# Local attention one round later: attention products behind the next chunk's turns, query products behind the scores

### What is the reference?

```python
def _L2_attn_ref(x, Wq, Wk, Wv, Wu, bu):
    EMB, HEADS, K = (64, 8, 32)
    b, t, e = x.shape
    h, k = (HEADS, K)
    tp = t + k - 1
    scale = e ** 0.25
    xp = jnp.pad(x, ((0, 0), (k - 1, 0), (0, 0)))
    q = (x @ Wq.T).reshape(b, t, h, e) / scale
    kk = (xp @ Wk.T).reshape(b, tp, h, e) / scale
    v = (xp @ Wv.T).reshape(b, tp, h, e)
    idx = jnp.arange(t)[:, None] + jnp.arange(k)[None, :]
    dot = jnp.einsum('bthe,btkhe->bthk', q, kk[:, idx])
    attn = jax.nn.softmax(dot, axis=-1)
    out = jnp.einsum('bthk,btkhe->bthe', attn, v[:, idx])
    return out.reshape(b, t, h * e) @ Wu.T + bu

# in reference(): b is 8 here
t = t + _L2_attn_ref(_ln_t(t), L2_attn_Wq, L2_attn_Wk, L2_attn_Wv, L2_attn_Wu, L2_attn_bu)
```

### What was edited?

TensorE's round becomes scores i+1, queries i+2, output i-2, turns i, attention i-1. ScalarE and VectorE take the chunks in a matching order, and the taking of the probabilities of chunk i waits in addition for the attention products of chunk i-1, which read the same tile. All loops make one round more.

```diff
@@ TensorE
                 def body(i):
                     if loops(i, 1):
                         scores(i + 1)
-                    if loops(i, -1):
-                        output(i - 1)
-                    turn_probs(i)
                     if loops(i, 2):
                         query(i + 2)
-                    attend(i)
+                    if loops(i, -2):
+                        output(i - 2)
+                    if loops(i):
+                        turn_probs(i)
+                    if loops(i, -1):
+                        attend(i - 1)
...
-                for i in range(CHUNKS):
+                for i in range(CHUNKS + 1):
                     body(i)
                 output(LAST)
@@ ScalarE
                 def take_probs(i):
                     act.wait_ge(pt_ok, 2 * i + 1)
+                    if i:
+                        act.wait_ge(z_ok, i)
...
                 def body(i):
-                    take_probs(i)
+                    if loops(i, 2):
+                        take_queries(i + 2)
                     if loops(i, 1):
                         exps(i + 1)
-                    if loops(i, 2):
-                        take_queries(i + 2)
-                    take_heads(i)
+                    if loops(i, -1):
+                        take_heads(i - 1)
+                    if loops(i):
+                        take_probs(i)
...
-                for i in range(CHUNKS):
+                for i in range(CHUNKS + 1):
@@ VectorE
                 def take_probs(i):
                     dve.wait_ge(pt_ok, 2 * i + 2)
+                    if i:
+                        dve.wait_ge(z_ok, i)
...
                 def body(i):
                     if loops(i, 1):
                         largest(i + 1)
-                    if loops(i, -1):
-                        add(i - 1)
-                    if loops(i, 1):
                         shift(i + 1)
-                    take_probs(i)
                     if loops(i, 2):
                         take_queries(i + 2)
+                    if loops(i, -2):
+                        add(i - 2)
                     if loops(i, 1):
                         sums(i + 1)
+                    if loops(i):
+                        take_probs(i)
...
-                for i in range(CHUNKS):
+                for i in range(CHUNKS + 1):
                     body(i)
                 add(LAST)
```

### What did one profiled run look like?

The page is one execution under the profiler, slowest core; times in us unless marked ns, Lnnn a source line. Parts: engine busy times, 40 slices in busy tenths (PEclk is TensorE's granted clock), DMA queues, the critical chain, the costliest instruction groups (busy, mean ns, idle before and its releaser), DMA issues. The chain is left out here.

```text
span 1266.8 us, 38018 instructions
## 1 busy us (share of the span) xinstructions
PE 1154.3 (91%) x16560; PEld 865.2 (68%) x16560; DVE 764.4 (60%) x1434; ACT 630.8 (50%) x1223; POOL 247.0 (19%) x260
## 2 busy tenths in 40 slices
PE   8999997999887798899879999999999999978776
PEld 5343335877676687788666778777877889866454
DVE  2994115766765577778645656565655655566672
ACT  2997763433677555445444443444344444443351
POOL 3200001760398422222231000000100000003000
PEclk9757998998999799999979999999999999999998
DMA  5910000000000012221127300000000000042002
GB/s 115 128 17 1 1 2 1 6 2 2 2 2 1 24 47 57 52 55 44 25 65 170 74 2 2 10 10 2 2 14 6 2 2 2 2 91 45 1 1 67
DMA packets 63650, 36.48 MB, mean 29 GB/s; under 512 B 31325, under 2 KB 62109, under 8 KB 63485
## 3 DMA queue, kind: packets, MB, share of 16 engines
q1 hardware_dynamic: 63101, 32.99, 12.6%
q10 hardware_dynamic: 384, 1.07, 0.3%
HBM read 22.38 MB, written 2.21 MB: 19 GB/s over the span
## 5 line engine op out<-in xcount | busy, mean ns | idle before, releaser
L1249 PE MATMUL sp_y<-hankel,sp_ut 128*64 128x256 f16 (+1 forms) x1536 | 137.6, 272 | 0.0
L1397 DVE TENSOR_TENSOR sp_sums_lo<-sp_y,sp_sums_hi 128x512 bf16<-128x512 f32 x128 | 85.2, 687 | 43.1 <-ACT sp_sums_hi L1361 42.8
L1233 PE MATMUL sp_y<-hankel_sum,sp_ut 128*64 128x512 f16 x768 | 111.1, 382 | 0.0
L1233 PE MATMUL sp_y<-hankel,sp_ut 128*64 128x512 f16 x768 | 110.9, 381 | 0.0
L1245 PE MATMUL sp_y<-hankel,sp_late 128*64 128x258 f16 (+1 forms) x1024 | 110.3, 273 | 0.0
L1249 PEld LDWEIGHTS sp_y<-hankel,sp_ut 128*64 128x64 f16 x1536 | 96.2, 109 | 0.2
L1361 ACT CAST sp_sums_hi<-sp_y 128x512 f16<-128x512 f32 x128 | 71.7, 587 | 49.2 <-PE sp_y L1249 48.3
L1370 ACT CAST sp_sums_hi<-sp_whole 128x512 f16<-128x512 f32 x64 | 42.6, 665 | 101.6 <-DVE sp_whole L1403 101.6
L1245 PEld LDWEIGHTS sp_y<-hankel,sp_late 128*64 128x64 f16 x1024 | 71.6, 109 | 27.1 <-issue 0.2
L1314 PE MATMUL sp_o<-sp_sums_hi,mix 128*64 128x128 f16 (+2 forms) x1024 | 87.8, 272 | 1.0 <-DVE sp_sums_lo L1406 1.0
L1403 DVE TENSOR_TENSOR sp_whole<-sp_y,sp_shared 128x512 f32<-128x512 f32 x64 | 44.2, 691 | 70.6 <-PE sp_y L1249 70.6
(11 more groups left out here) (386 smaller groups left out, 2790.3 us busy)
## 6 DMA issues: line engine op xcount, KB each, us to landing
hankel<-phi_rows SPq DMA_DIRECT2D x32, 160.0 KB, 3.3
hankel_sum<-phi_rows SPq DMA_DIRECT2D x32, 128.2 KB, 3.2
win_xt<-normed SPq DMA_DIRECT2D x64, 56.0 KB, 2.4
ex_w<-in_L_ffn_weight SPq DMA_DIRECT2D x1, 2080.0 KB
m_plus<-in_L_ffn_M_phi_plus SPq DMA_DIRECT2D x2, 1024.0 KB, 13.6
m_minus<-in_L_ffn_M_phi_minus SPq DMA_DIRECT2D x2, 1024.0 KB, 16.2
sp_late<-sp_ut SPq DMA_DIRECT2D x32, 64.0 KB, 2.1
out<-x SPq DMA_DIRECT2D x8, 256.0 KB, 3.8
```

The costliest lines, as they stand in the source:

```text
L1233: mm = nc.tensor.matmul(out[HALF[a], :, :], ut[g % 2][:, hu, b, s, a, :], table[:, hf, 2 * j:2 * j + 2, lo + 1 - a:lo + 1 - a + SPAN], sta ...
L1249: mm = nc.tensor.matmul(out[HALF[a], :, P + a:SPAN], ut[g % 2][:, hu, b, s, a, :], m.hankel[:, hf, some, CORNER:CORNER + P - a], start=Fal ...
L1397: nc.vector.tensor_tensor(summed(sums_lo, b, r), by_parity(y_ps[r]), summed(sums_hi, b, r), ALU.subtract).then_inc(y_c[r], 1)
```

### How long did it take before?

| | us |
|---|---|
| median of 3 runs | 1270.33 (1269.8 to 1272.96) |
| the profiled execution | 1268.53 |
| its span in the profile | 1266.8 |
| PE busy | 1154.3 (91%) |
| DVE busy | 764.4 (60%) |
| ACT busy | 630.8 (50%) |
| POOL busy | 247.0 (19%) |

### What happened to the run time?

Run time went up by 1.1%.

| | before | after |
|---|---|---|
| median, us | 1271.36 (4 runs, 1269.8 to 1272.96) | 1288.72 (4 runs, 1284.3 to 1294.45) |
| profiled execution, us | 1268.53 | 1292.48 |
| its span, us | 1266.8 | 1290.7 |

The ratio after to before is 1.011, with a 95% interval of 1.007 to 1.015: slower, by 9 to 19 us.

What follows compares the result with a forecast made beforehand. The prediction took TensorE as the limit in the window attention. The steady rounds would give 0 to 2 us, from the heads' wait, and the end would add 2, for a sum near +1 to +2 us: 1272 us, range 1267 to 1278.

Steps and rivals of the forecast that it cites:

- TensorE is the limit there: In the window attention TensorE bounds the time; from 470 to 620 us it idles only about 13 us in 25 chunks.
- 12.7 us of its idle time are long gaps put down to issue, and the change removes no wait there: TensorE, 470 to 620 us: 14 long issue gaps, inside the scores or ahead of the output, where no wait is removed.
- The new wait for the sum costs 0.2 us in each round, if anything: Attention waits for VectorE's sum of two chunks before, some 3.3 us behind the scores; 0.2 us a round would give 1277 us.
- the strongest rival: Steady rounds run tighter once no engine's lateness is passed on, for about 1264 us; faster had a chance of 0.15.
- The rounds could run tighter, a quarter us each, for about 1264 us: A quarter us saved in each of 32 rounds once no engine's lateness is passed on; faster had a chance of 0.15.
- The extra round costs 3.2 us at the end, 1 of it returned: After the last turns, attention 30, heads, output and sum replace one taking of probabilities: 3.2 us more, about 1 back, so +2.
- Of five groups, two seams overlap before and after: Of a round's five product groups, each about 1 us, two seams overlap before and two after the change; no work is removed.

### Why was the prediction wrong?

The prediction was 1272 us, 1267 to 1278, with no change as the likeliest case; measured was 1288.72 us, 1.1% slower (0.7 to 1.5%). **The main cause: TensorE's instructions come in blocks of 256, and with the new order the next block comes too late twice in two rounds instead of once, because TensorE's sequencer, which runs ahead of the products, meets the attention's wait for the residual sum right behind the short group of turns, and the next block comes only after that wait is over.** With the sum taken from a constant tile the changed kernel took 1287.92 us; with the same kernel's attention freed of that one wait, 1261.03 us.

- *TensorE is the limit there*: right. Before the change it was busy for 136 of 150 us, and every variant follows its gaps.
- *12.7 us of its idle time are long gaps put down to issue, and the change removes no wait there*: this step failed. The prediction took these gaps for a fixed cost of the instructions and carried them over unchanged. They were 27.7 us in the same 150 us after the change. The prediction read them as inside the scores or ahead of the output; in the trace five of the six at the output stand in the middle of its products, where the code has no wait. Each stands a multiple of 256 instructions from the others: 80 idle instructions put ahead of the stage moved all of the gaps by 80. A gap's size is the time by which a block is late, and that depends on how fast the block before it runs through and on when its packet starts; both depend on the order.
- *The new wait for the sum costs 0.2 us in each round, if anything*, the second thought on the strongest rival, with 1277 us: it named the right wait and gave it the wrong price. As idle time of the products it is 0.2 us in 150 us in the kernel with the constant tile. But its instruction packets start 2.5 to 4.0 us behind a block's entry where 0.6 to 1.9 us is usual, and TensorE then stops for up to 2.3 us in the scores that follow the attention, with no engine named. Taking away this one wait took 19.9 us off the stage. The price is the sequencer's: in the changed kernel it stood at this wait for 31.8 us from 470 to 620 us, without the wait for 1.7 us.
- *The rounds could run tighter, a quarter us each, for about 1264 us*, the strongest way to the faster side: the tightening is there, but the gaps outweigh it. Without gaps, three blocks (about two rounds) in the middle of the stage run 10.5 us instead of 11.1. With the query products put back between turns and attention, and the later attention kept, the kernel took 1269.22 us, 0.5% less than before (0.2 to 0.8%), though the stage itself took 203.9 us in the profiled execution of either.
- *The extra round costs 3.2 us at the end, 1 of it returned*: about right. From the last turns to the end of the last sum it is 8.8 us, and 6.3 before, so 2.4 more. The lines of the changed kernel's end:

```profile
642.72 0.85 PEld L943 LDWEIGHTS t_ps<-ident,win_probs 128*128 128x128 f32 x8 [0.17 <-issue]
...
651.13 0.35 DVE L1070 SCALAR_TENSOR_TENSOR x<-z_ps,win_bias,x 128x128 f32<-128x128 f32 x1 [3.58 <-PE z_ps L950]
```

- *Of five groups, two seams overlap before and after*: true of the products, and without weight. The order of the groups matters through what stands between a block's entry and the next wait. With the query products between turns and attention, 65 more instructions come ahead of attention's wait, and from 480 to 620 us no packet starts later than 2.3 us behind a block's entry.

What was shown: that the gaps are block ends (by the count and by the shift), that the queries' place brings the late packets, that TensorE's sequencer stands at the wait for the sum while products still run (by its own rows), that this wait makes the packets late (by taking it away), and that data transfers are no more than a part: with hardly any between 470 and 620 us the changed kernel took 1282.89 us, 1.007 of the kernel before (1.004 to 1.010). What was only argued: that the sequencer asks for no block while it stands. The packets' times fit it, 1.0 to 2.4 us behind the end of its stand, but no row shows the request itself. Open is why some packets come at +2.0 to +2.7 us even with that wait gone.

Some 6 us of the profiled execution's 24 are none of the stage's: behind it, in code that is the same, TensorE had 1.2 GHz in place of 2.4 for longer. Two dips lie in the stage as well, at 508.8 and 604.4 us, 3.4 us each, just behind gaps of 2.5 and 2.0 us; the blocks that begin there ran 5.7 and 5.8 us where others that begin in the scores ran 4.3.

### What carries over to other kernels?

Where an engine runs through hundreds of small instructions in each round, number them and divide by 256: gaps "by issue" at one remainder are late instruction blocks, and a fixed count per round tells which groups the next ends will fall into. Then a wait's price is not only the idle time it shows: one that stands close behind a block's entry and is satisfied late can hold up the next block and be paid for in a later group, with nobody named. Put work that waits for nothing (here the query products) ahead of such a wait, or let it depend on an older result.

### What did the hardware show that had not been expected?

- An instruction packet of 16,384 bytes takes 0.9 to 1.6 us, and TensorE went on 2.2 to 3.0 us after the packet's start at nearly every gap. From 480 to 620 us every block that was through in 2.0 to 2.6 us led to a gap, in both kernels; one that took 4.2 us or more led to none of over 0.3 us.
- The three latest instruction packets of the changed kernel, +4.2 to +4.3 us, are those that start just behind the issue of a table load for the next stage; its other late ones came at +2.7 to +3.4 us. With the token loads gone and the table loads out of the stretch, the latest came at +3.3 us. The ratio to the kernel before was then 1.007 in place of 1.011, which the intervals don't tell apart.
- A semaphore wait of TensorE has a row of its own in the trace, recorded when the wait is over: 0.04 us behind the end of the sum that it waited for. So the sequencer's place can be read: in the changed kernel it stood at that wait for up to 1.8 us in a round, where the products showed no idle time for it.
- 381 instructions per round put three block ends into two rounds, and 762 is 6 short of 768, so the ends drift by 6 instructions in two rounds. The changed kernel's first rounds, up to 475 us, had one gap in two rounds and took 12.0 us for three blocks; from 488 us on each block that began in the queries brought the second gap.
